# Dealing a mixture of experts between attention steps: a later and even deal, straight ScalarE code, and tokens turned by VectorE

## The chip, the cores and the metric

The kernel runs on one core of a Trainium2 chip. The metric is the time of one execution on the device in microseconds (us), as the median of several runs. One execution was also profiled; its trace is what the prediction reads. PE is TensorE, DVE VectorE, ACT ScalarE, POOL GpSimd, SP SyncE.

## The reference

Input x is 2 x 2048 tokens of 256 features, f32. It is normalized, and the result goes two ways: through attention (16 heads of 16 features over all 2048 tokens of a batch, then a smaller attention over channels), and through a layer of eight experts of which each token takes one.

```python
xn = _layernorm(x, axis=-1)
x = x + attention(xn, ...) + experts(xn, ...)

# token attention, for each batch and head:
qk = (x @ Wqk), v = (x @ Wv)                  # n = 2048, dh = 16
logits = (2.0 * dot - q2[..., :, None] - q2[..., None, :]) / sqrt(dh) * tau
out = softmax(logits) @ v

# experts: 8 of them, 256 -> 1024 -> 256
probs = softmax(xn @ router_W + router_b); top1 = argmax(probs)
h = relu(xn @ W1[e] + b1[e]); y = h @ W2[e] + b2[e]
out = probs[top1] * y[top1]
```

## The kernel before

The kernel has three parts. The first (to about 108 us of the span) normalizes, projects and routes. The last (from about 1334 us) gathers the experts' results, adds and runs the channel attention. Between them lies the loop that the change touches: 512 steps g, 16 for each of 32 pairs of batch and head. A step treats 128 keys against 2048 queries.

On PE a step is, in the order of the code: `logits(g+1)`, the expert units dealt to step g, then `values(g)`. `logits` (L1103) makes the logits block of the next step in two halves of two matmuls, each half in two PSUM banks of its own; a half may start when ACT has taken the same half of the block before (semaphore probs_ready). ACT takes each half with one exponential of 128x1024 (L981) into one of four buffers in SBUF. `values` (L1117) multiplies by the values of the head, four matmuls in four column strips, each recorded as two.

The experts' work hides in these steps. The routed tokens lie in DRAM in 39 tiles of 128 rows (x_slots), each tile for one expert. Per tile there are units: two x (the tokens are turned by a product with the unit matrix, L1143, one unit for each 128 features, after which DVE copies both from PSUM, L1000); for each of eight slices f of the hidden layer two h (L1154; after the second DVE adds the bias and takes the maximum with zero, L1006, "the h take"); and for each f one y (L1132; after the eighth DVE adds the bias of y, L1012, which frees the tile's slot). A unit is four matmuls in four column strips (eight records). x and h results go through a ring of two PSUM banks: the unit after the next may not begin until DVE has taken the bank (ring_taken).

`expert_plan` deals the units to the steps: x and h weigh 1, y weighs 2, together 1326. From START = 48 each step g may have dealt at most total * (g + 1 - START) // (LAST - 2 - START). A y may come one step after its h at the earliest, and the h of a tile one step after its x. If a unit isn't ready, the deal stops there for this step and the next one gets more.

SP's queue loads a tile's tokens, W1, b1, W2 and b2 (`load_tile`, L869) into one of three slots when the y of three tiles before is taken, and the stacked q and k of each head (`fill_stack`, L294 to L301) when the head before the last has used its buffer. The first three tiles are loaded at step 34. POOL's queue stores the results.

ACT's code is a loop of four steps (`four`, L966 to L981), steps 0 to 3 written out ahead of it: it loads the head's scale into a register at each pass, and works out the semaphore values it waits for in registers.

Of the kernel before, what the change touches and what calls it, by code (L numbers as in the profile page):

```python
# [46 lines left out]
def build(nc, x, Wqk_t, Wv_t, Wo_t, tau_t, Wqk_c, Wv_c, Wo_c, tau_c, ln1_w, ln1_b, ln2_w, ln2_b,  # L47
# [34 lines left out]
    with ExitStack() as ctx:  # L82
# [653 lines left out]
        START = 48  # L736
# [5 lines left out]
        TILE_DMAS = 5  # L742
# [13 lines left out]
        ring_taken = sem("ring_taken")  # L756
        y_ready = sem("y_ready")
# [4 lines left out]
        def expert_plan():  # L762

            WEIGHT = {"x": 1, "h": 1, "y": 2}
            firsts = []
            for n in range(SLOT_TILES):
                firsts += [("x", n, c) for c in range(KC)]
                firsts += [("h", n, f, c) for f in range(FC) for c in range(KC)]
            seconds = [("y", n, f) for n in range(SLOT_TILES) for f in range(FC)]
            total = sum(WEIGHT[u[0]] for u in firsts + seconds)  # L770
            steps, placed, done = [[] for _ in range(LAST)], {}, 0
            for g in range(START, LAST):
                due = min(total, total * (g + 1 - START) // (LAST - 2 - START))

                def ready(u):
                    if u[0] == "y":
                        return placed.get(("h", u[1], u[2], KC - 1), g) < g
                    if u[0] == "h":
                        return (placed.get(("x", u[1], KC - 1), g) < g
                                and (u[1] == 0 or ("y", u[1] - 1, u[2]) in placed))  # L780
                    return True
                while done < due:
                    pick = None
                    if seconds and ready(seconds[0]) and done + 2 <= due:
                        pick = seconds.pop(0)
                    elif firsts and ready(firsts[0]):
                        pick = firsts.pop(0)
                    elif seconds and ready(seconds[0]):
                        pick = seconds.pop(0)
                    if pick is None:  # L790
                        break
                    placed[pick] = g
                    steps[g].append(pick)
                    done += WEIGHT[pick[0]]
            assert done == total
            return steps

        def use_numbers():

            uses = {}  # L800
            for n in range(SLOT_TILES):
                for u in [("x", n)] + [("h", n, f) for f in range(FC)]:
                    uses[u] = len(uses)
            return uses
# [49 lines left out]
        with nc.Block() as block:  # L854
            @block.sync
            def _(sp):
# [5 lines left out]
                def load_tile(n):  # L862
# [7 lines left out]
                    get(xs[:, tt], x_slots[n * P:(n + 1) * P, :])  # L870
# [86 lines left out]
            def _(act):  # L957
# [7 lines left out]
                def four(q, route=False):  # L965
                    act.reg_load(head_scale, tau_bits[0:1, bass.ds(q, 1)])  # L966
# [20 lines left out]
                with act.Fori(1, LAST // DEEP) as q:  # L987
                    four(q)

            @block.vector  # L990
            def _(dve):
                nc.vector.memset(ps[:, AV], 0.0).then_inc(o_cleared, 1)

                def take_unit(u, use):

                    kind, n = u[0], u[1]
                    if kind == "x" and u[2] == KC - 1:
                        k = use[("x", n)]
                        dve.wait_ge(ring_ready, k + 1)
                        nc.vector.tensor_copy(xsT[:, n % SLOTS].rearrange("p c t -> p (c t)"), ps[:, bank(k), 0:KC * P]  # L1000
                                              ).then_inc(ring_taken, 1)
                    elif kind == "h" and u[3] == KC - 1:
# [80 lines left out]
                for g in range(LAST):  # L1083
                    if g % TB == 0 and g > 0:
                        turn_o(g // TB - 1)
                    for u in plan[g]:
                        take_unit(u, use)
                    if g % TB == 0 and g > 0:
# [3 lines left out]
            def _(pe):  # L1092
# [29 lines left out]
                def expert(u, use):  # L1122
# [14 lines left out]
                    if kind == "x":  # L1137
                        c, k = u[2], use[("x", n)]
                        if c == 0:
                            at_least(pe, ring_taken, k - 1)  # L1140
                            pe.wait_ge(tile_loaded[slot], 16 * TILE_DMAS * (n // SLOTS + 1))
                        for at in range(0, P, CW):
                            last = nc.tensor.matmul(ps[at:at + CW, bank(k), c * P:(c + 1) * P],  # L1143
                                                    xs[:, slot, c * P + at:c * P + at + CW],
                                                    ident[:, :], start=True, stop=True, tile_position=(0, at))
                    else:
                        f, c = u[2], u[3]
                        k = use[("h", n, f)]
                        if c == 0:
                            at_least(pe, ring_taken, k - 1)  # L1150
                            if f == 0:
                                pe.wait_ge(ring_taken, use[("x", n)] + 1)
                        for at in range(0, P, CW):
                            last = nc.tensor.matmul(ps[at:at + CW, bank(k), 0:P],  # L1154
                                                    w1s[:, slot, c, f * P + at:f * P + at + CW], xsT[:, slot, c],
                                                    start=(c == 0), stop=(c == KC - 1), tile_position=(0, at))
# [529 lines left out]
```

## Time and profile before

| | |
|---|---|
| runs | 1458.42, 1460.48, 1463.12 us, median 1460.48 |
| profiled execution | 1458.97 us, its span 1457.3 us |
| PE busy | 1386.4 us, 95% of the span |
| ACT busy | 1074.8 us, 74% |
| DVE busy | 391.0 us, 27% |
| exponentials L981 | 1024, 990.8 us busy |
| turning by PE, L1143 | 624 records, 29.0 us |
| DMA, queue of SP | 116440 packets, 45.1% of 16 engines |

A busy PE is not PE at its limit: its matmuls overlap, and their ends are modelled. What counts is the distance from one start to the next. The granted clock of PE is given in tenths or as a share of 2.4 GHz: 1.00 is 2.4 and 0.50 is 1.2 GHz.

### The profile page before, as it was taken

How to read it: one execution, taken by the hardware profiler on the slowest of the kernel's cores; microseconds unless marked ns; L12 is line 12 of the kernel's file. 1: busy time of each engine (PE TensorE's matmuls, PEld its weight loads, DVE VectorE, ACT ScalarE, POOL GpSimd, SP SyncE). 2: the span in 40 equal slices, each digit the busy share in tenths (PEclk: the TensorE clock that was granted, in tenths of full speed). 3: DMA queues.
4: the chain of work that ended last, by engine and by line, in shares of the span. 5: the costliest groups of instructions: out<-in, count | busy, mean ns of one | idle time of the engine just before them, and what ended most of it. 6: DMA issues, size and time to landing. Idle time of an engine off the chain costs nothing. (4 is left out here: it accounts for less than half of the span.)

```text
span 1457.3 us, 36958 instructions
## 1 busy us (share of the span) xinstructions
PE 1386.4 (95%) x15203; PEld 645.2 (44%) x15203; DVE 391.0 (27%) x971; ACT 1074.8 (74%) x1183; POOL 220.2 (15%) x311
## 2 busy tenths in 40 slices
PE   7999489999999999999999999999999999998978
PEld 5662123444444444444444444444444444444767
DVE  5764001111111111111111111111111111112987
ACT  5559378888888888888788888888878888885122
POOL 2110710010000001001000100100100010000870
PEclk9999689999999999999999999999999999999999
DMA  5679428445544533644544544554564464631433
GB/s 170 223 228 259 126 53 229 108 113 120 158 107 104 171 100 101 175 106 106 166 108 107 154 129 108 134 149 108 126 158 108 107 168 116 181 112 52 142 108 115
DMA packets 125670, 197.19 MB, mean 135 GB/s; under 512 B 22360, under 2 KB 91864, under 8 KB 122072
## 3 DMA queue, kind: packets, MB, share of 16 engines
q1 hardware_dynamic: 116440, 177.22, 45.1%
q0 software_dynamic: 9088, 17.84, 4.2%
q8 instruction: 118, 1.93, 0.6%
q14 instruction: 24, 0.20, 0.1%
HBM read 154.63 MB, written 36.08 MB: 131 GB/s over the span
## 5 line engine op out<-in xcount | busy, mean ns | idle before, releaser
L981 ACT ACTIVATE shared<-ps 128x1024 f32<-128x1024 f32 x1024 | 990.8, 1022 | 234.2 <-PE ps L1103 209.4
L1117 PE MATMUL ps<-shared,work 128*17 128x512 f32 x4096 | 539.2, 598 | 0.0
L1103 PE MATMUL ps<-mov,stat 52*128 52x512 f32 x2048 | 418.8, 472 | 36.3 <-ACT shared L981 18.1
L1103 PEld LDWEIGHTS ps<-mov,stat 52*128 52x128 f32 x2048 | 185.6, 185 | 534.7 <-ACT shared L981 455.0
L1006 DVE TENSOR_SCALAR work<-ps,work 128x128 f32<-128x128 f32 x312 | 109.4, 351 | 715.4 <-PE ps L1154 708.0
L1154 PE MATMUL ps<-work,XNW 128*32 128x128 f32 x4992 | 209.0, 275 | 0.5
L1132 PE MATMUL ps<-XNW,work 128*32 128x256 f32 x2496 | 199.4, 391 | 0.0
L1154 PEld LDWEIGHTS ps<-work,XNW 128*32 128x32 f32 x4992 | 137.2, 109 | 78.0 <-issue 34.1
L1117 PEld LDWEIGHTS ps<-shared,work 128*17 128x17 f32 x4096 | 112.1, 98 | 23.8 <-issue 13.8
L827 POOL DMA_DIRECT2D y_slots<-work x40 | 22.6, 564 | 489.0 <-DVE work L1012 484.7
L354 POOL TENSOR_TENSOR work<-V,bv 128x256 f32<-128x256 f32 x32 | 24.5, 767 | 465.9 <-PE ps L1117 465.9
L1132 PEld LDWEIGHTS ps<-XNW,work 128*32 128x32 f32 x2496 | 49.1, 108 | 86.0 <-issue 86.0
L822 POOL DMA_DIRECT2D a_turned<-work x128 | 62.8, 497 | 99.8 <-DVE work L852 96.5
L840 DVE STREAM_TRANSPOSE work<-ps 128x512 f32<-128x512 f32 x32 | 22.9, 717 | 150.8 <-PE ps L1117 146.0
L1315 ACT COPY late<-ps 128x512 f32<-128x512 f32 x16 | 8.6, 589 | 60.5 <-PE ps L1537 35.6
L940 POOL DMA_INDIRECT x_slots<-XNW,pos_u x32 | 31.1, 972 | 64.5 <-DVE pos_u L1074 55.1
L1012 DVE TENSOR_TENSOR work<-ps,early 128x256 f32<-128x256 f32 x39 | 16.5, 424 | 89.6 <-PE ps L1132 89.6
L1528 PE MATMUL ps<-wo,V 128*128 128x256 f32 x128 | 30.4, 394 | 6.0 <-DVE ps L1372 5.4
L1304 POOL DMA_INDIRECT shared<-y_slots,pos_u x32 | 32.0, 999 | 8.8 <-issue 8.8
L686 PE MATMUL ps<-early,shared 128*128 128x256 f32 x128 | 32.0, 407 | 0.0
L678 PE MATMUL ps<-shared,early 128*128 128x512 f32 x64 | 31.9, 644 | 0.0
L1609 PE MATMUL ps<-XNW,late 128*128 128x256 f32 x128 | 28.6, 380 | 1.1 <-DVE XNW L1475 1.1
(169 smaller groups left out, 676.1 us busy)
## 6 DMA issues: line engine op xcount, KB each, us to landing
XNW<-in_L_ffn_W_dram SPq DMA_DIRECT2D x78, 1024.0 KB, 7.1
stat<-q_parts SPq DMA_DIRECT2D x192, 128.0 KB
mov<-q_parts SPq DMA_DIRECT2D x192, 64.0 KB
xg<-in_L_attn_x_dram SPq DMA_DIRECT2D x16, 512.0 KB, 5.3
q_parts<-XNW SPq DMA_DIRECT2D x16, 512.0 KB, 5.6
y_slots<-work POOLq DMA_DIRECT2D x40, 128.0 KB, 2.2
x_slots<-work SPq DMA_DIRECT2D x1, 4992.0 KB, 16.4
early<-x_slots SPq DMA_DIRECT2D x39, 128.0 KB, 2.1
```

Source lines behind the costliest of these rows:

```text
L678: last = nc.tensor.matmul(ps[:, 3 + M], wqk[:, c, M * P:(M + 1) * P], zT[:, par, c], start=(c == 0), stop=(c == KC - 1))
L686: last = nc.tensor.matmul(ps[:, 5 + k, t * D:(t + 1) * D], zT[:, par, c, (2 * k + t) * P:(2 * k + t + 1) * P], wv[:, c], start=(c == 0), s ...
L822: nc.gpsimd.dma_start(a_turned[head * DH:(head + 1) * DH, j * 512:(j + 1) * 512], o_cols[32 * j:32 * j + DH]).then_inc(o_stored, 16)
L940: nc.gpsimd.indirect_dma_start(x_slots, bass.IndirectOffsetOnAxis(ap=pos_u[:, t:t + 1], axis=0), XN[:, t], None).then_inc(scattered, 16)
L981: nc.scalar.activation(probs[:, k, half * 1024:(half + 1) * 1024], ps[:, 2 * half:2 * half + 2].rearrange("p a b -> p (a b)"), ACT.Exp, sc ...
L1006: nc.vector.tensor_scalar(hT[:, f], ps[:, bank(k), 0:P], b1s[:, n % SLOTS, f:f + 1], 0.0, ALU.add, ALU.max).then_inc(ring_taken, 1)
L1103: last = nc.tensor.matmul(ps[:, 2 * half + r], stat[rows, hh, m * P:(m + 1) * P], mov[rows, hh, half * 512:(half + 1) * 512], start=True, ...
L1117: last = nc.tensor.matmul(ps[32 * j:32 * j + VW, AV], Vh[:, hh, m], probs[:, g % DEEP, j * 512:(j + 1) * 512], start=(m == 0), stop=(m == ...
L1132: ins = nc.tensor.matmul(ps[at:at + CW, Y, 0:D], hT[:, f, at:at + CW], w2s[:, slot, f], start=(f == 0), stop=(f == FC - 1), tile_position= ...
L1154: last = nc.tensor.matmul(ps[at:at + CW, bank(k), 0:P], w1s[:, slot, c, f * P + at:f * P + at + CW], xsT[:, slot, c], start=(c == 0), stop ...
L1304: nc.gpsimd.indirect_dma_start(YG[:, t], None, y_slots, bass.IndirectOffsetOnAxis(ap=pos_u[:, t:t + 1], axis=0)).then_inc(gathered, 16)
L1528: last = nc.tensor.matmul(ps[:, 2 + k, t * D:(t + 1) * D], AT[:, b, c, cols], wo[:, c], start=(c == 0), stop=(c == KC - 1))
```

## The change

Three things at once. The deal starts at step 92 and has no x units, so 1248 units fall on 418 steps, three each. ACT's code is a loop for steps 4 to 47 alone and written out after that, with the waits as constants, and the scale is loaded once a head. The tokens of a tile come by four DMAs, each for 32 partitions, so that each 32x32 block needs only to be turned in its place; one DVE transposition (`turn_x`) does that for all 16 blocks, behind the h takes of the step of the tile before's y(FC - 3), and for the first tile at step 91.

```diff
-        START = 48
+        START = 92
+        LOOPED = 3 * TB
-        TILE_DMAS = 5
+        TILE_DMAS = 8
+        QUADS = 4
+        QUAD = P // QUADS
...
-            WEIGHT = {"x": 1, "h": 1, "y": 2}
+            WEIGHT = {"h": 1, "y": 2}
...
-                firsts += [("x", n, c) for c in range(KC)]
-                firsts += [("h", n, f, c) for f in range(FC) for c in range(KC)]
+                for f in range(FC):
+                    firsts += [("h", n, f, c) for c in range(KC)]
...
-                        return (placed.get(("x", u[1], KC - 1), g) < g
-                                and (u[1] == 0 or ("y", u[1] - 1, u[2]) in placed))
-                    return True
+                        return u[1] == 0 or ("y", u[1] - 1, u[2]) in placed
...
-                    get(xs[:, tt], x_slots[n * P:(n + 1) * P, :])
+                    rows = x_slots[n * P:(n + 1) * P, :].rearrange("(t c) (k a r) -> a c k t r", c=QUAD, k=KC, r=QUAD)
+                    for a in range(QUADS):
+                        get(xs[a * QUAD:(a + 1) * QUAD, tt].rearrange("c (k t r) -> c k t r", k=KC, t=QUADS), rows[a])
...
-                    act.reg_load(head_scale, tau_bits[0:1, bass.ds(q, 1)])
+                    if not isinstance(q, int) or q % (TB // DEEP) == 0:
+                        act.reg_load(head_scale, tau_bits[0:1, bass.ds(q, 1)])
...
-                with act.Fori(1, LAST // DEEP) as q:
+                with act.Fori(1, LOOPED // DEEP) as q:
+                    four(q)
+                for q in range(LOOPED // DEEP, LAST // DEEP):
                     four(q)
...
+                def turn_x(n):
+
+                    dve.wait_ge(tile_loaded[n % SLOTS], 16 * TILE_DMAS * (n // SLOTS + 1))
+                    nc.vector.transpose(xsT[:, n % SLOTS].rearrange("p c t -> p (c t)"), xs[:, n % SLOTS]
+                                        ).then_inc(x_turned, 1)
...
-                    if kind == "x" and u[2] == KC - 1:
-                        k = use[("x", n)]
-                        dve.wait_ge(ring_ready, k + 1)
-                        nc.vector.tensor_copy(xsT[:, n % SLOTS].rearrange("p c t -> p (c t)"), ps[:, bank(k), 0:KC * P]
-                                              ).then_inc(ring_taken, 1)
...
+                    if g == START - 1:
+                        turn_x(0)
...
                         take_unit(u, use)
+                        if u[0] == "y" and u[2] == FC - 3 and u[1] + 1 < SLOT_TILES:
+                            turn_x(u[1] + 1)
...
-                    if kind == "x":
-                        c, k = u[2], use[("x", n)]
-                        if c == 0:
-                            at_least(pe, ring_taken, k - 1)
-                            pe.wait_ge(tile_loaded[slot], 16 * TILE_DMAS * (n // SLOTS + 1))
...
+                    if c == 0:
+                        at_least(pe, ring_taken, k - 1)
+                        if f == 0:
                             pe.wait_ge(tile_loaded[slot], 16 * TILE_DMAS * (n // SLOTS + 1))
+                            pe.wait_ge(x_turned, n + 1)
```

The order of PE around the second tile's beginning, before. L1103 are logits, L1117 values, L1132 y, L1143 x and L1154 h units (four matmuls each):

```order
L1132 MATMUL ps<-XNW,work 32x256 x4
L1143 MATMUL ps<-ident,early 32x128 x4
L1117 MATMUL ps<-shared,work 17x512 x4
L1103 MATMUL ps<-mov,stat 128x512 x4
L1143 MATMUL ps<-ident,early 32x128 x4
L1117 MATMUL ps<-shared,work 17x512 x4
L1103 MATMUL ps<-mov,stat 128x512 x4
L1154 MATMUL ps<-work,XNW 32x128 x20
L1117 MATMUL ps<-shared,work 17x512 x4
```

The second x unit has a step for itself, and the next step gets five h units. The same engine in the new program, in its second, third and fourth step with experts; the same lines are now L1111 (logits), L1125 (values), L1140 (y) and L1153 (h):

```order
L1111 MATMUL ps<-mov,stat 128x512 x4
L1140 MATMUL ps<-XNW,work 32x256 x4
L1153 MATMUL ps<-work,XNW 32x128 x4
L1125 MATMUL ps<-shared,work 17x512 x4
L1111 MATMUL ps<-mov,stat 128x512 x4
L1153 MATMUL ps<-work,XNW 32x128 x12
L1125 MATMUL ps<-shared,work 17x512 x4
L1111 MATMUL ps<-mov,stat 128x512 x4
L1140 MATMUL ps<-XNW,work 32x256 x4
L1153 MATMUL ps<-work,XNW 32x128 x4
```

A step now holds one y and one h, or three h; of the 418 steps six hold one y alone.

ACT in its loop, before: the third and the fourth step of a pass.

```order
L977 ISA
L39 REGISTER_ALU [waits logits_ready]
L981 ACTIVATE shared<-ps 128x1024 [waits av_done]
L977 REGISTER_ALU
L981 ACTIVATE shared<-ps 128x1024 [waits logits_ready]
L977 ISA
L981 ACTIVATE shared<-ps 128x1024 [waits av_done,logits_ready]
L977 REGISTER_ALU
L981 ACTIVATE shared<-ps 128x1024 [waits logits_ready]
```

In the first three steps of a pass the first exponential's wait for the logits stands on a register instruction, in the fourth on the exponential. ACT in the new program, where one head ends and the next begins:

```order
L982 ACTIVATE shared<-ps 128x1024 [waits av_done,logits_ready]
L982 ACTIVATE shared<-ps 128x1024 [waits logits_ready]
L967 TENSOR_LOAD tau_x
L982 ACTIVATE shared<-ps 128x1024 [waits av_done,logits_ready]
L982 ACTIVATE shared<-ps 128x1024 [waits logits_ready]
```

From step 48 on every exponential has its waits on itself, and no register instruction is left between two steps.

DVE around the turn of the second tile, before and in the new program (L1006, now L1010, are h takes; L1012, now L1016, the take of y):

```order
L1006 TENSOR_SCALAR work<-ps,work 128x128 [waits ring_ready] x8
L1000 COPY work<-ps 128x256 [waits ring_ready]
L1012 TENSOR_TENSOR work<-ps,early 128x256 [waits y_ready]
L1006 TENSOR_SCALAR work<-ps,work 128x128 [waits ring_ready] x2
L840 STREAM_TRANSPOSE work<-ps 128x512 [waits av_done,o_ready]
```

```order
L1010 TENSOR_SCALAR work<-ps,work 128x128 [waits ring_ready] x2
L1000 STREAM_TRANSPOSE work<-early 128x256 [waits tile_loaded1]
L1010 TENSOR_SCALAR work<-ps,work 128x128 [waits ring_ready] x3
L1016 TENSOR_TENSOR work<-ps,early 128x256 [waits y_ready]
L1010 TENSOR_SCALAR work<-ps,work 128x128 [waits ring_ready] x6
```

The copy waited for PE's x units; the transposition waits for the tile's loads and stands before the last three h takes of the tile ahead.

## Rows read from the trace of the kernel before

**Rows 1.** Stretches: length, L1103 busy on PE and PEld (count), granted clock, DMA.
```profile
192.23:195.22 2.99, 1.22 (x5) 0.50 (x5) 0.50 0.00 0
213.48:241.72 28.24, 13.44 (x58) 5.22 (x58) 1.00 0.95 283
241.72:1331.10 1089.38, 367.41 (x1848) 165.68 (x1849) 1.00 0.48 125
```

**Rows 2.** Timeline of ACT, steps without experts: start, us, what, [idle before, releaser].
```profile
228.41 3.77 ACT L981 ACTIVATE shared<-ps 128x1024 f32<-128x1024 f32 x4 [0.27 <-PE ps L1103]
232.44 3.78 ACT L981 ACTIVATE shared<-ps 128x1024 f32<-128x1024 f32 x4 [0.26 <-PE ps L1103]
```

**Rows 3.** Timeline of PE, starts of five full steps and of the next.
```profile
444.74 0.73 PE L1103 MATMUL ps<-mov,stat 52*128 52x512 f32 x4
...
447.05 0.74 PE L1103 MATMUL ps<-mov,stat 52*128 52x512 f32 x4
...
449.37 0.81 PE L1103 MATMUL ps<-mov,stat 52*128 52x512 f32 x4
...
451.75 0.74 PE L1103 MATMUL ps<-mov,stat 52*128 52x512 f32 x4
...
454.06 0.81 PE L1103 MATMUL ps<-mov,stat 52*128 52x512 f32 x4
...
456.44 0.50 PE L1103 MATMUL ps<-mov,stat 52*128 52x512 f32 x2
```

**Rows 4.** Timeline of ACT in the same five steps.
```profile
445.28 1.94 ACT L981 ACTIVATE shared<-ps 128x1024 f32<-128x1024 f32 x2 [0.50 <-PE ps L1103]
447.68 1.94 ACT L981 ACTIVATE shared<-ps 128x1024 f32<-128x1024 f32 x2 [0.46 <-PE ps L1103]
449.99 1.94 ACT L981 ACTIVATE shared<-ps 128x1024 f32<-128x1024 f32 x2 [0.38 <-PE ps L1103]
452.38 1.94 ACT L981 ACTIVATE shared<-ps 128x1024 f32<-128x1024 f32 x2 [0.44 <-PE ps L1103]
454.61 1.94 ACT L981 ACTIVATE shared<-ps 128x1024 f32<-128x1024 f32 x2 [0.29 <-PE ps L1103]
```

**Rows 5.** Timeline of PE: a step of one y, then one of three h.
```profile
512.86 0.73 PE L1103 MATMUL ps<-mov,stat 52*128 52x512 f32 x4
...
514.95 1.03 PE L1103 MATMUL ps<-mov,stat 52*128 52x512 f32 x4
...
517.56 0.73 PE L1103 MATMUL ps<-mov,stat 52*128 52x512 f32 x4
```

**Rows 6.** Timeline of PE: two x units and the values behind them.
```profile
436.32 0.62 PE L1143 MATMUL ps<-ident,early 128*32 128x128 f32 x16
436.76 1.04 PE L1117 MATMUL ps<-shared,work 128*17 128x512 f32 x8
```

**Rows 7.** Groups of DVE by line: busy us, mean ns, idle us before them.
```profile
L852 DVE STREAM_TRANSPOSE work<-work 128x512 f32<-128x512 f32 x32 | 22.8, 712 | 1.1
L1000 DVE COPY work<-ps 128x256 f32<-128x256 f32 x39 | 16.5, 422 | 30.2 <-PE ps L1143 29.3
```

**Rows 8.** Timeline of SP: a tile's load, first, second and last issue.
```profile
579.69 0.33 SPq L869 DMA_DIRECT2D early<-x_slots  x1
580.21 0.41 SPq L869 DMA_DIRECT2D XNW<-in_L_ffn_W_dram  x1
...
581.82 2.47 SPq L869 DMA_DIRECT2D early<-in_L_ffn_b_dram  x1
```

**Rows 9.** DMA from 579 to 600 us: SP's queue (packets, MB, share); b2's landing (us).
```profile
q1 hardware_dynamic: 2244, 3.59, 66.3%
...
early<-in_L_ffn_b_dram SPq DMA_DIRECT2D x1, 128.0 KB, 12.9
```

**Rows 10.** Waits of SP's queue: us in total, times, longest.
```profile
SPq L866 <- DVE work L1012: 409.5, 30, 25.2
```

More of the change, by code:

```diff
@@ L756, in build @@
         ring_taken = sem("ring_taken")
+        x_turned = sem("x_turned")
         y_ready = sem("y_ready")
@@ L798, in use_numbers @@
         def use_numbers():
[L800 to L804, printed above, removed]
+            return {("h", n, f): n * FC + f for n in range(SLOT_TILES) for f in range(FC)}
         def step_of(plan, unit):
@@ L992, in _ @@
                 nc.vector.memset(ps[:, AV], 0.0).then_inc(o_cleared, 1)
+                def turn_x(n):
+                    dve.wait_ge(tile_loaded[n % SLOTS], 16 * TILE_DMAS * (n // SLOTS + 1))
+                    nc.vector.transpose(xsT[:, n % SLOTS].rearrange("p c t -> p (c t)"), xs[:, n % SLOTS]
+                                        ).then_inc(x_turned, 1)
                 def take_unit(u, use):
                     kind, n = u[0], u[1]
-                    if kind == "x" and u[2] == KC - 1:
-                        k = use[("x", n)]
-                        dve.wait_ge(ring_ready, k + 1)
-                        nc.vector.tensor_copy(xsT[:, n % SLOTS].rearrange("p c t -> p (c t)"), ps[:, bank(k), 0:KC * P]
-                                              ).then_inc(ring_taken, 1)
-                    elif kind == "h" and u[3] == KC - 1:
+                    if kind == "h" and u[3] == KC - 1:
                         f = u[2]
@@ L1136, in expert @@
                         return
-                    if kind == "x":
-                        c, k = u[2], use[("x", n)]
-                        if c == 0:
-                            at_least(pe, ring_taken, k - 1)
-                            pe.wait_ge(tile_loaded[slot], 16 * TILE_DMAS * (n // SLOTS + 1))
[L1142 to L1156, printed above, removed]
+                    f, c = u[2], u[3]
+                    k = use[("h", n, f)]
+                    if c == 0:
+                        at_least(pe, ring_taken, k - 1)
+                        if f == 0:
+                            pe.wait_ge(tile_loaded[slot], 16 * TILE_DMAS * (n // SLOTS + 1))
+                            pe.wait_ge(x_turned, n + 1)
+                    for at in range(0, P, CW):
+                        last = nc.tensor.matmul(ps[at:at + CW, bank(k), 0:P],
+                                                w1s[:, slot, c, f * P + at:f * P + at + CW], xsT[:, slot, c],
+                                                start=(c == 0), stop=(c == KC - 1), tile_position=(0, at))
                     if c == KC - 1:
```

## The prediction

> **What bounds the kernel now.** I read the stretches first, then the timelines of PE and ACT inside them, step by step. A step g is: logits(g+1) on PE (four matmuls of L1103, in two halves), the expert units dealt to g, then the value product of g (L1117); ACT takes the two halves of each logits block with one exponential each (L981). A step's length is the distance from one start of L1103 to the next. [rows 1] gives the means: 14 steps without expert work take 28.24 us, 2.017 us each; the 462 steps from the first expert step (1848 matmuls of L1103, four a step) take 1089.38 us, 2.358 us each. These 462 steps are three quarters of the span, and the change lies in them alone.
>
> Without expert work ACT and PE wait for each other in turn. In [rows 2] four exponentials run without a break for 3.77 us, then ACT is idle 0.26 us until PE has made the next logits; one such round is 232.44 - 228.41 = 4.03 us, two steps.
>
> With expert work PE is never idle, yet a step of the same work has two lengths. The starts in [rows 3] are 2.31, 2.32, 2.38, 2.31 and 2.38 us apart, all with three units. The reason is in [rows 4]. The second half of the next logits needs the banks that the second exponential is reading. That exponential ends at start + 1.94 us: 447.22, 449.62, 451.93, 454.32. Against the L1103 start that follows it (447.05, 449.37, 451.75, 454.06) this is 0.17, 0.25, 0.18 and 0.26 us late, and the steps that begin there are 2.32, 2.38, 2.31 and 2.38 us long. So an end up to 0.18 us after the start costs nothing, and one at 0.25 us costs 0.07 us.
>
> Who sets the lateness? ACT starts its first exponential 0.54 to 0.55 us after L1103 in the first and last of the five steps, and 0.62 to 0.63 us after it in the three between ([rows 3, 4]). Those two are the fourth of a round of ACT's loop: as the order of ACT shows, there the wait for the logits stands on the exponential itself, in the other three on a register instruction ahead of it. The loop's form of wait thus costs 0.08 us a step. The lateness of the next step is 0.63 + 1.94 - length: after a 2.31 step 0.26, so the next is 2.38; after 2.38 it is 0.19, so the next is 2.31. That is the alternation.
>
> Uneven steps cost more. In [rows 5] a step with one y alone is 2.09 us long, but the next, three units, takes 2.61 us: 4.70 for five units, as long as two full steps with six.
>
> **The change, part by part.**
>
> Transposition off PE. 78 x units go (624 records of L1143). Two take 436.76 - 436.32 = 0.44 us [rows 6], so 78 take 17.2 us of PE time. This is no term of its own: with 1248 units in place of 1326, three a step, the experts fit in 418 full steps instead of 462 steps, and the deal starts at 92 instead of 48.
>
> 44 more steps without expert work (48 to 91). In the loop's form 2.017 us each [rows 1]. Straight code shortens ACT's wake once in a round of two steps, by the 0.08 us above: (4.03 - 0.08) / 2 = 1.975 us. Bounds: 2.017 if nothing is gained, 1.83 if ACT ran without any break (3.77 us for four less 1.94 us for two, [rows 2, 4]). I take 1.975, the row next to it being the short wake of [rows 4]: 44 x 1.975 = 86.9 us.
>
> 418 steps of three units (6 of them only y, each followed by a full one). Now every wake is short: lateness 0.54 + 1.94 - 2.31 = 0.17 us, below the 0.18 at which [rows 3, 4] still show a step of 2.31. Every step should therefore repeat at 2.31 us: 418 x 2.31 = 965.6 us.
>
> Sum: 86.9 + 965.6 = 1052.5 us in place of 1089.38, a gain of 36.9 us.
>
> What is added, and what hides it. The DVE transposition of 128x256 replaces a copy of 0.42 us; it costs between that and the 0.71 us of one twice as wide [rows 7]. I take 0.42, the row of the same size; 39 of either are no load on an engine that is busy 27% of the span. On DVE the turn for tile n+1 stands behind the h takes of the step of y(n, 5), and in DVE's queue the later h takes, on which PE's ring of two banks hangs, stand behind it: at most 0.71 us, while the y that needs such a take comes a step later, and PE's next bank is the other one. PE's first h of a tile now names three semaphores (ring, load, turn); it comes two steps, 4.6 us, after the step that releases the turn. An extra wait may put the weight load behind by what [rows 3] show as the longer step, 0.07 us: 39 x 0.07 = 2.7 us at worst, none if it is issued early as the others are. I take none and keep 2.7 for the range.
>
> The tokens come as 1024 packets of 128 bytes for a tile, in place of 128 of 1 KB. SP issues three more DMAs: 0.33 us was one, the x piece with its 256 rows is nearest to W1's 256, 0.41 us [rows 8], so 4 x 0.41 - 0.33 = 1.3 us more. On the wires 896 more packets: nothing if bytes alone count, and, at the mean of this queue (66.3% of 16 engines for 21 us over 2244 packets, 99 ns, [rows 9]), 896 x 99 / 16 = 5.5 us. A tile's loads land by 581.82 + 12.9 = 594.7, 15.0 us after the first issue [rows 8, 9]. The slot is free after y(n, 7), and the turn of tile n+3 comes 18 steps later in the new deal: 41.6 us. 15.0 + 1.3 + 5.5 = 21.8 us, so 19.8 us are left, and the cost is nothing. Queued behind the longer issue on SP are the stack loads of the next head, due 16 steps (37 us) later.
> The Trainium skill (DMA: Bandwidth & Descriptors, Specifications) speaks against this part: transfers under 512 B fall below line rate and are read, changed and written back. By it the pieces would cost nearer to the upper end than to nothing; the sum would be the same by either, as long as the 19.8 us hold.
>
> SP's order, POOL's and the three tiles loaded at step 34 stay as they are; ACT's scale is loaded once a head, behind an exponential that is already running.
>
> **The rivals.**
>
> A. The short wake does nothing in full steps, which stay at the mean of 2.31 and 2.38, 2.345 us, or at the measured mean of 2.358. Then 44 x 2.017 + 418 x 2.345 to 2.358 = 1069.0 to 1074.4 us, a gain of 15 to 20 us: 1440 to 1445 us. For it: other waits may set the longer step. Against it: the 2.32 us step in [rows 3] that follows a 2.31 one and a short wake, where a long wake gives 2.38 each time.
>
> B. Tiles come late, so that DVE waits in its queue with the h takes behind it, and PE with it. It decides from 19.8 us on; each us beyond costs up to 36 us, for the 36 tiles loaded while the experts run. At 1 us late the gain is gone (1460 us), at 2 us the kernel takes 1495 us. Against it: SP waits 30 times for y with 409.5 us in all [rows 10], so loads are not held up by SP.
>
> C. The clock. PE rests in the 44 added steps. At the lower level a step without experts takes 2.99 us at a granted 0.50 [rows 1]; 44 x 2.99 + 965.6 = 1097.2 us, 7.8 us more than before: 1468 us. Against it: the 14 steps in [rows 1], the same work, ran at a granted clock of 1.00.
> By the Trainium skill (TensorE: Matmul & The Clock Gate, Part 1: The HAM clock gate) the clock is throttled unless activity releases it, so a more idle PE is the way to lose it; by that rule rival C would be the result, and the trace speaks against it for this amount of rest.
>
> **How the numbers follow.** The profiled execution took 1458.97 us, 0.1% below the median of the three runs, 1460.48. 1458.97 - 36.9 = 1422.1; on the median's scale 1423.6, and I predict 1423.5 us. The forecast's own bounds: 1.83 in the empty steps takes off 6.4 us, and 2.30 in the full ones 4 more; 2.7 for waits and 1.8 for empty steps at 2.017 put on 4.5: 1413 to 1428.
> Chances: forecast 0.72; A 0.17; B 0.06 (two thirds of it past the gain); C 0.03; something unforeseen that eats the gain 0.02. The range reaches to A, since the forecast alone holds less than 8 in 10: 1413 to 1446. Faster by over 0.3% (which is what a measurement here can tell from no change): 0.72 + 0.17 = 0.89; within 0.3%: 0.04; slower: 0.07.
>
> **What would show it.** The new profile has no L1143; the distance from the first expert matmul to the last falls to some 966 us; the steps ahead of it, 48 to 91, are 1.975 us long; in full steps ACT starts 0.54 us after the logits each time, the second exponential ends 0.17 us after the next start, and the starts are 2.31 us apart with no alternation. Steps that still alternate show rival A. DVE idle before the turn with a DMA as its releaser shows B, a granted clock of 0.5 between 242 and 330 us shows C. I am wrong if PE waits for x_turned, or if full steps settle at another length than 2.31.

## The result, and the profile after

Over ten runs each the kernel before has a median of 1455.71 us (1452.97 to 1463.12) and the changed one 1417.99 us (1415.84 to 1421.32). The ratio is 0.9734 [0.9714, 0.9753]: 37.7 us less by the medians. The profiled execution took 1415.01 us, its span is 1413.3 us.

The stretch of 462 steps on which the prediction rests, from the start of step 48 to the start of step 510, in the windows of the changed kernel (length, L1111 busy on PE and on PEld, the weight loads of PE, with counts, granted clock, DMA share, GB/s):

```profile
233.36:320.25 86.89, 42.79 (x177) 16.38 (x178) 1.00 0.28 46
320.25:1286.04 965.79, 308.05 (x1673) 155.17 (x1673) 1.00 0.53 137
233.36:1286.04 1052.68, 350.84 (x1849) 171.55 (x1849) 1.00 0.51 130
```

This answers to [rows 1]. Before, the same 462 steps took 1089.38 us; now they take 1052.68 us, 36.7 us less. The first row holds the 44 steps 48 to 91 without expert work: 86.89 / 44 = 1.975 us each. The second holds the 418 steps with it: 965.79 / 418 = 2.3105 us each. The granted clock is 1.00 in both.

In the steps without experts ACT runs four exponentials without a break, and its idle time ahead of them, 0.26 us in [rows 2], is now 0.16 us (timeline of ACT):

```profile
279.44 3.79 ACT L982 ACTIVATE shared<-ps 128x1024 f32<-128x1024 f32 x4 [0.16 <-PE ps L1111]
283.40 3.78 ACT L982 ACTIVATE shared<-ps 128x1024 f32<-128x1024 f32 x4 [0.17 <-PE ps L1111]
287.34 3.79 ACT L982 ACTIVATE shared<-ps 128x1024 f32<-128x1024 f32 x4 [0.16 <-PE ps L1111]
```

A round of two steps is 3.96 and 3.94 us long, against 4.03.

Full steps no longer alternate. The timeline of PE, starts of the logits, which answers to [rows 3]:

```profile
445.24 0.74 PE L1111 MATMUL ps<-mov,stat 52*128 52x512 f32 x4
...
447.56 0.74 PE L1111 MATMUL ps<-mov,stat 52*128 52x512 f32 x4
...
449.88 0.74 PE L1111 MATMUL ps<-mov,stat 52*128 52x512 f32 x4
...
452.19 0.73 PE L1111 MATMUL ps<-mov,stat 52*128 52x512 f32 x4
...
454.50 0.73 PE L1111 MATMUL ps<-mov,stat 52*128 52x512 f32 x4
```

And of ACT in the same steps, which answers to [rows 4]:

```profile
445.79 1.94 ACT L982 ACTIVATE shared<-ps 128x1024 f32<-128x1024 f32 x2 [0.37 <-PE ps L1111]
448.11 1.94 ACT L982 ACTIVATE shared<-ps 128x1024 f32<-128x1024 f32 x2 [0.38 <-PE ps L1111]
450.42 1.94 ACT L982 ACTIVATE shared<-ps 128x1024 f32<-128x1024 f32 x2 [0.37 <-PE ps L1111]
452.73 1.94 ACT L982 ACTIVATE shared<-ps 128x1024 f32<-128x1024 f32 x2 [0.37 <-PE ps L1111]
```

The starts are 2.31 to 2.32 us apart, ACT begins 0.54 to 0.55 us behind each, and the second exponential ends at 447.73, 450.05 and 452.36, 0.17 us behind the next start each time. Where before a long and a short step took turns, each step now repeats the one ahead of it.

The groups, waits and page rows of what the change adds: DVE's turn (busy us, mean ns, idle us before), SP's wait for a free slot, the waits of PE and of its weight loads for ACT in the 462 steps (us, times, longest), and SP's DMA queue (packets, MB, share of 16 engines):

```profile
L1000 DVE STREAM_TRANSPOSE work<-early 128x256 f32<-128x256 f32 x39 | 16.7, 428 | 0.0
```
```profile
SPq L864 <- DVE work L1016: 374.0, 34, 19.8
```
```profile
PEld ps L1111 <- ACT shared L982: 388.2, 485, 0.9
...
PE ps L1111 <- ACT shared L982: 3.8, 21, 0.2
```
```profile
q1 hardware_dynamic: 153256, 177.22, 47.4%
```

DVE never stands idle ahead of a turn, so no tile came late. PE's own waits in the 462 steps are this one row, 3.8 us. The weight loads wait for ACT ahead of the logits, 388.2 us (390.3 before), beside a PE that is busy. Neither PE nor its weight loads wait for DVE.

The two profiled executions differ by 1458.97 - 1415.01 = 44.0 us, more than the 36.7 us of the stretch. Of the rest 8.4 us lie ahead of it (it begins at 233.36 us, before at 241.72), and behind it the changed kernel takes 1.1 us longer. The order of work ahead of step 48 is the same in both. Part of the 8.4 us is scatter: the kernel with the expert units ahead of the logits, profiled twice below, reaches this point at 233.5 and at 238.3 us. But 4.7 us of them lie in the steps 16 to 47 (92.0 us, before 96.8), and there eight profiles of kernels with the turn and with straight code from step 48 take 92.0 to 93.1 us, the kernel with the turn alone 96.7. Why these steps differ is open. The medians, 37.7 us apart, leave 1 us for all that lies outside the stretch.

### The profile page after: what moved, and what is told of

Its sections match the earlier page's. It is cut to its first block and busy times, and to the rows that moved or that the text cites. A ratio compares the mean times of both kernels' runs of the same rounds, so it can differ in the third digit from the quotient of the medians.

```text
span 1413.3 us, 34427 instructions
## 1 busy us (share of the span) xinstructions
PE 1348.7 (95%) x14579; PEld 633.4 (45%) x14579; DVE 388.2 (27%) x971; ACT 1073.6 (76%) x1183; POOL 222.0 (16%) x311
## 5 line engine op out<-in xcount | busy, mean ns | idle before, releaser
L1125 PE MATMUL ps<-shared,work 128*17 128x512 f32 x4096 | 539.8, 599 | 0.0
L1111 PE MATMUL ps<-mov,stat 52*128 52x512 f32 x2048 | 402.6, 459 | 32.1 <-ACT shared L982 24.0
L1111 PEld LDWEIGHTS ps<-mov,stat 52*128 52x128 f32 x2048 | 191.4, 185 | 515.5 <-ACT shared L982 459.9
L1010 DVE TENSOR_SCALAR work<-ps,work 128x128 f32<-128x128 f32 x312 | 109.3, 350 | 659.4 <-PE ps L1153 650.5
L1153 PE MATMUL ps<-work,XNW 128*32 128x128 f32 x4992 | 214.6, 275 | 0.0
L1140 PE MATMUL ps<-XNW,work 128*32 128x256 f32 x2496 | 199.4, 391 | 0.0
L1153 PEld LDWEIGHTS ps<-work,XNW 128*32 128x32 f32 x4992 | 142.5, 110 | 79.7 <-issue 27.1
L1125 PEld LDWEIGHTS ps<-shared,work 128*17 128x17 f32 x4096 | 107.6, 98 | 27.1 <-issue 24.2
L1140 PEld LDWEIGHTS ps<-XNW,work 128*32 128x32 f32 x2496 | 49.1, 108 | 80.1 <-issue 80.1
L1016 DVE TENSOR_TENSOR work<-ps,early 128x256 f32<-128x256 f32 x39 | 16.6, 424 | 92.9 <-PE ps L1140 92.9
L1527 PEld LDWEIGHTS ps<-wo,V 128*128 128x128 f32 x128 | 25.5, 204 | 10.6 <-DVE ps L1371 6.0
```

The source lines that it names most:

```text
L1010: nc.vector.tensor_scalar(hT[:, f], ps[:, bank(k), 0:P], b1s[:, n % SLOTS, f:f + 1], 0.0, ALU.add, ALU.max).then_inc(ring_taken, 1)
L1111: last = nc.tensor.matmul(ps[:, 2 * half + r], stat[rows, hh, m * P:(m + 1) * P], mov[rows, hh, half * 512:(half + 1) * 512], start=True, ...
L1125: last = nc.tensor.matmul(ps[32 * j:32 * j + VW, AV], Vh[:, hh, m], probs[:, g % DEEP, j * 512:(j + 1) * 512], start=(m == 0), stop=(m == ...
L1140: ins = nc.tensor.matmul(ps[at:at + CW, Y, 0:D], hT[:, f, at:at + CW], w2s[:, slot, f], start=(f == 0), stop=(f == FC - 1), tile_position= ...
L1153: last = nc.tensor.matmul(ps[at:at + CW, bank(k), 0:P], w1s[:, slot, c, f * P + at:f * P + at + CW], xsT[:, slot, c], start=(c == 0), stop ...
L1527: last = nc.tensor.matmul(ps[:, 2 + k, t * D:(t + 1) * D], AT[:, b, c, cols], wo[:, c], start=(c == 0), stop=(c == KC - 1))
```

## The experiments

The theory to be tested, L for lateness: a step takes f + max(0, lateness - 0.18), where f is PE's own time, 1.645 us and 0.222 us for each expert unit, so 2.31 for three units and 2.09 for two (a y counts as two); the lateness is the time from the logits to the first exponential (0.54 us in straight code and in the fourth step of a pass of the loop, 0.63 in its other three) plus 1.94 us for two exponentials, less the length of the step before. What a short step saves, the next one then pays back. The stretch named below is always that of the 462 steps.

**Undoing ACT's straight code.**

```diff
-        LOOPED = 3 * TB
+        LOOPED = LAST
```

> The changed kernel with ACT's loop kept for all 512 steps; deal and turning as changed. Theory L (a step is lengthened by what the second exponential ends later than 0.18 us after the next start, and the loop's wait adds 0.08 us to that): steps 48 to 91 go from 1.975 to 2.017 us, full steps alternate again between 2.31 and 2.38 us with ACT starting 0.62 us after the logits in three of four; stretch of 462 steps 1071 us in place of 1052.7, so about 18 us slower than the changed kernel (some 1436 us). Rival P (PE's own work alone sets full steps, the shorter steps come from dealing them evenly): full steps stay at 2.31, only 2 us slower (1420 us).

Measured: 1433.92 us, ratio 0.9864 [0.9847, 0.988]; the stretch takes 1069.83 us. The alternation is back (timeline of PE):

```profile
444.36 0.73 PE L1111 MATMUL ps<-mov,stat 52*128 52x512 f32 x4
...
446.67 0.82 PE L1111 MATMUL ps<-mov,stat 52*128 52x512 f32 x4
...
449.06 0.73 PE L1111 MATMUL ps<-mov,stat 52*128 52x512 f32 x4
...
451.37 0.81 PE L1111 MATMUL ps<-mov,stat 52*128 52x512 f32 x4
...
453.76 0.73 PE L1111 MATMUL ps<-mov,stat 52*128 52x512 f32 x4
```

Starts 2.31, 2.39, 2.31, 2.39 us apart, ACT 0.625 us behind the logits in the median step. The straight code is worth 17.1 us of the 36.7, through the wake of one instruction. By rival P it would have been 2 us.

**Undoing the start at step 92.**

```diff
-        START = 92
+        START = 48
```

> The changed kernel with the deal from step 48 in place of 92: the same 1248 units on 462 steps, 2.70 a step, so that steps of two and of three units are mixed. Theory L: what a step of two units saves is given back by the next, since two steps in a row can't take less than their PE work and the exponentials allow; the stretch of 462 steps takes 1066 us in place of 1052.7, 14 us slower than the changed kernel (1432 us). Rival P: steps cost 1.645 us and 0.222 us a unit, the PE time that lies idle in steps 48 to 91 is used, 462 x 1.645 + 1248 x 0.222 = 1037 us, 16 us faster than the changed kernel (1402 us).

Measured: 1429.83 us, ratio 0.9834 [0.9818, 0.9851]; the stretch takes 1065.78 us. The 1248 units are now dealt from step 48 on, and 138 of the 462 steps hold two units in place of three. The timeline of PE, a step with two (one y), the step behind it, and the next:

```profile
449.58 0.73 PE L1111 MATMUL ps<-mov,stat 52*128 52x512 f32 x4
...
451.68 0.94 PE L1111 MATMUL ps<-mov,stat 52*128 52x512 f32 x4
...
454.20 0.73 PE L1111 MATMUL ps<-mov,stat 52*128 52x512 f32 x4
```

The short step takes 2.10 us, the full one behind it 2.52 us: 4.62 us for five units, as long as two full steps with six. In the full one the logits themselves take 0.94 us in place of 0.73: their second half stands waiting for the banks that the second exponential still reads (it ends at 452.06 us, 0.38 behind the logits' start). So every unit saved in a step of its own is given back. By theory L a step and the one behind it together take 0.54 + 1.94 - 0.18 = 2.30 us and the PE work of the second: 4.61 us here, and 3.95 for two steps without experts. A saving stays only where the step behind is short as well, as in such a row of steps.

**ACT's straight code alone, in the kernel before.**

```diff
+        LOOPED = 3 * TB
...
-                with act.Fori(1, LAST // DEEP) as q:
+                with act.Fori(1, LOOPED // DEEP) as q:
+                    four(q)
+                for q in range(LOOPED // DEEP, LAST // DEEP):
                     four(q)
```

> The kernel before with ACT's code written out from step 48 and nothing else changed (turning on PE, 1326 units from step 48). Theory L: full steps go to 2.31 us where no short step stands before them, the pairs of a short and a long step stay; 15 us faster than before (1441 us). Rival P: no faster than before by more than 1 us, since PE has the same work.

Measured: 1440.09 us, ratio 0.9905 [0.9877, 0.9933]; the stretch takes 1074.61 us, 14.8 us less, and ACT starts 0.542 us behind the logits. The largest of the three parts so works without the other two.

**The start at step 92 alone, in the kernel before.**

```diff
-        START = 48
+        START = 92
```

> The kernel before with the deal from step 92 and nothing else changed: 1326 units on 418 steps, 3.17 a step, ACT in its loop. Theory L: 44 steps at 2.017 us, then 418 steps of some 2.42 us; the stretch takes about 6 us longer than before (1462 us). Rival P: PE's idle time in 44 steps is lost in full, 44 x (2.017 - 1.645) = 16 us slower than before (1472 us). A rival by which evenness is all: 418 steps at 2.345 + 0.17 x 0.222 = 2.383 us, 8 us faster than before.

Measured: 1454.56 us, ratio 1.001 [0.9993, 1.0026], which is no change. The stretch takes 1093.62 us, 4.2 us more (windows):

```profile
233.80:322.53 88.73, 42.27 (x176) 16.37 (x176) 1.00 0.27 42
322.53:1327.42 1004.89, 322.24 (x1673) 147.98 (x1674) 1.00 0.51 132
233.80:1327.42 1093.62, 364.51 (x1849) 164.35 (x1850) 1.00 0.49 124
```

With the 78 x units still on PE there are 1326 units for 418 steps, 3.17 a step; 2.404 us a step. Theory L expected some 6 us more, its rivals 16 us more and 8 us less, so it comes nearest; what it misses here is said behind the table below. The run does show that the later start is no gain of its own: it needs the room that the turn on DVE makes.

**The turn on DVE alone**, with its pieces and its new deal of units, from step 48, and ACT in its loop (the part with `turn_x` is cut short):

```diff
-            WEIGHT = {"x": 1, "h": 1, "y": 2}
+            WEIGHT = {"h": 1, "y": 2}
...
-                    get(xs[:, tt], x_slots[n * P:(n + 1) * P, :])
+                    for a in range(QUADS):
+                        get(xs[a * QUAD:(a + 1) * QUAD, tt].rearrange("c (k t r) -> c k t r", k=KC, t=QUADS), rows[a])
...
+                def turn_x(n):
```

> The kernel before with the turning alone taken from PE to DVE: deal from step 48 (1248 units in place of 1326), ACT in its loop. Theory L: 78 units less, but steps of two units give back what they save at the loop's longer wake: stretch 1078 us against 1089.4 before, 11 us faster than before (1444 us). Rival P: 78 x 0.222 = 17 us faster (1438 us).

Measured: 1442.02 us, ratio 0.9897 [0.988, 0.9913]; the stretch takes 1077.60 us, 11.8 us less. PE lost 78 units of 0.222 us, 17.3 us, and kept a gain of 11.8.

The seven combinations that ran, by their 462 steps (only straight code with the later start, without the turn, did not run):

| ACT straight | turn on DVE | start 92 | us | against before |
|---|---|---|---|---|
| no | no | no | 1089.38 | |
| yes | no | no | 1074.61 | -14.8 |
| no | yes | no | 1077.60 | -11.8 |
| no | no | yes | 1093.62 | +4.2 |
| yes | yes | no | 1065.78 | -23.6 |
| no | yes | yes | 1069.83 | -19.6 |
| yes | yes | yes | 1052.68 | -36.7 |

The later start is worth +4.2 us alone, -7.8 behind the turn, -13.1 behind both. Three parts that alone give -22.4 us together give -36.7: the turn brings the work down to what 418 steps hold at three units, and the short wake lets these steps repeat at 2.31.

Theory L can be added up step by step, with the units that each step was dealt and 0.54 or 0.63 us from the logits to the first exponential. For the four kernels of the table with the turn it gives 1078.3, 1066.0, 1070.9 and 1052.5 us in the table's order, where 1077.60, 1065.78, 1069.83 and 1052.68 were measured; the steps without experts are among them. For the three kernels with x units it gives 1087.3, 1072.1 and 1089.3 us, and they take 2.0, 2.5 and 4.3 us more. The theory lacks a term there. In 12, 12 and 23 steps that hold four or more h and x units, the ring of two banks runs full: PE's weight loads wait for an h take, and the step is 0.24 us longer than the theory has it (waits of the kernel before in the 462 steps, then of the one with the later start alone):

```profile
PEld ps L1154 <- DVE work L1006: 3.7, 12, 0.3
```
```profile
PEld ps L1154 <- DVE work L1006: 6.4, 21, 0.3
...
PEld ps L1143 <- DVE work L1006: 0.6, 2, 0.3
```

The changed kernel has no such step. That is some 3 us of its gain, which the prediction's account of the kernel before did not name.

**The tokens in one DMA.** Rows of 1 KB as they lie in memory, 128 packets a tile in place of 1024 and one issue in place of four. The blocks then do not lie where the turn wants them, so the experts get mixed up tokens and the result is wrong; the work on the engines is the same, and only the time counts.

```diff
-        TILE_DMAS = 8
+        TILE_DMAS = 5
...
-                    for a in range(QUADS):
-                        get(xs[a * QUAD:(a + 1) * QUAD, tt].rearrange("c (k t r) -> c k t r", k=KC, t=QUADS), rows[a])
+                    get(xs[:, tt], x_slots[n * P:(n + 1) * P, :])
```

> The changed kernel with a tile's tokens brought by one DMA of 128 rows of 1 KB, as before the change, and then turned on DVE all the same; the blocks do not lie where the turn wants them, so the experts get mixed up tokens and only the time counts. If the pieces are hidden, as the 19.8 us left for a tile say: within 1 us of the changed kernel, stretch 1052.7 us. If the four DMAs of 128-byte pieces cost on the path (rival: late tiles, contention with the loads of the stacks), this kernel is faster by that, 0.1 us a tile or more, 4 us.

Measured: 1415.14 us, ratio 0.9722 [0.9692, 0.9751]; the stretch takes 1052.34 us, 0.3 us less. SP's queue, and SP's wait for a free slot:

```profile
q1 hardware_dynamic: 116440, 177.22, 45.7%
```
```profile
SPq L864 <- DVE work L1014: 427.3, 34, 22.0
```

The pieces cost the span nothing. Their price shows on engines that have time: with the pieces SP waits 53 us less for slots (374.0 against 427.3), as it issues for longer, and the DMA engines move more packets. What these cost is read from the packet records of the changed kernel's trace: 39,936 packets of 128 bytes take 12.7 ns each, 508 us of engine time in all, where the 4992 packets of 1 KB in their place, at the 50.6 ns of that size, would take 253 us. The queue's shares are too coarse for this: the kernel before and this one move the same 116,440 packets, and their shares (45.1% and 45.7%) still differ by some 170 us of engine time.

**Taking the lateness away by splitting the logits.** If the second half of the logits comes late, an expert unit between the halves should hide it. Tried from step 92 and from step 48:

```diff
-                        logits(g + 1)
+                        logits(g + 1, (0,))
+                        if units:
+                            expert(units[0], use)
+                            units = units[1:]
+                        logits(g + 1, (1,))
...
-                    for u in plan[g]:
+                    for u in units:
```

> The changed kernel with the deal from step 92 as changed, and the first expert unit of a step between the two halves of the logits. Theory L: full steps are at PE's own 2.31 us already, so only the five pairs with a step of one y gain, 0.2 us each: stretch 1051 to 1053 us, 1416 to 1418 us in all. Rival: the later second half delays the exponential and with it the value product, full steps get longer by up to 0.2 us, 418 x 0.2 = 84 us slower.

> The changed kernel with the deal from step 48 (2.70 units a step), and on PE the first expert unit of a step put between the two halves of the logits, so that the second half is due 0.22 us (h first) or 0.44 us (y first) later. Theory L: that takes the lateness of the second exponential off the path, a step of two units then keeps what it saves, and the stretch of 462 steps follows PE's work alone: 462 x 1.645 + 1248 x 0.222 = 1037 us, against 1065.8 for the same deal without it and 1052.7 for the changed kernel; about 1402 us in all. Rival R (the two-unit steps are held up by something else, the ring or DVE's takes): pairs of 2.09 and 2.52 us stay, stretch 1066 us, 1430 us in all.

Measured: 1554.27 us from step 92, ratio 1.0665 [1.0647, 1.0684], and 1557.67 us from step 48, ratio 1.0694 [1.0669, 1.072]. Every expectation missed: it is a loss of some 136 us against the changed kernel, far beyond any that was expected. A full step takes 2.65 us in place of 2.31. The kernel split from step 92, timelines of PE and of its weight loads (PEld):

```profile
600.39 0.50 PE L1111 MATMUL ps<-mov,stat 52*128 52x512 f32 x2
600.82 0.43 PE L1153 MATMUL ps<-work,XNW 128*32 128x128 f32 x8
601.17 0.50 PE L1111 MATMUL ps<-mov,stat 52*128 52x512 f32 x2
601.61 0.65 PE L1153 MATMUL ps<-work,XNW 128*32 128x128 f32 x16
602.07 1.04 PE L1125 MATMUL ps<-shared,work 128*17 128x512 f32 x8
603.04 0.50 PE L1111 MATMUL ps<-mov,stat 52*128 52x512 f32 x2
```
```profile
600.39 0.19 PEld L1111 LDWEIGHTS ps<-mov,stat 52*128 52x128 f32 x2 [0.85 <-ACT shared L982]
600.82 0.16 PEld L1153 LDWEIGHTS ps<-work,XNW 128*32 128x32 f32 x8 [0.24 <-issue]
601.17 0.19 PEld L1111 LDWEIGHTS ps<-mov,stat 52*128 52x128 f32 x2 [0.20 <-issue]
601.60 0.38 PEld L1153 LDWEIGHTS ps<-work,XNW 128*32 128x32 f32 x16 [0.25 <-issue]
601.96 0.23 PEld L1125 LDWEIGHTS ps<-shared,work 128*17 128x17 f32 x8
```

The same two views of the changed kernel:

```profile
445.91 0.86 PE L1153 MATMUL ps<-work,XNW 128*32 128x128 f32 x24
446.59 1.04 PE L1125 MATMUL ps<-shared,work 128*17 128x512 f32 x8
```
```profile
445.24 0.41 PEld L1111 LDWEIGHTS ps<-mov,stat 52*128 52x128 f32 x4 [0.85 <-ACT shared L982]
445.91 0.59 PEld L1153 LDWEIGHTS ps<-work,XNW 128*32 128x32 f32 x24 [0.26 <-issue]
446.49 0.23 PEld L1125 LDWEIGHTS ps<-shared,work 128*17 128x17 f32 x8
```

The half, the unit, the half and the two units take 0.43, 0.35, 0.44 and 0.46 us, 1.68 in all. In the changed kernel the same work, four logits matmuls and three h, takes 446.59 - 445.24 = 1.35 us: 0.33 us less. The tile shapes tell two kinds of product apart: 52*128 for the logits, 128*32 and 128*17 for all the others. Where the kind stays, the next weight load runs ahead of its matmul (that of the values at 446.49, the matmul at 446.59). Where it changes, the load begins only with the matmul: 445.24, 445.91, and four times in the split, 600.39, 600.82, 601.17 and 601.60. The split makes four changes in a step in place of two, at some 0.17 us for each added one, of which the load that no longer runs ahead is about 0.1. ACT is idle 0.62 to 0.71 us a step here, so it is PE that is longer.
The Trainium skill (TensorEngine Tiling, Tiling Modes) has a rule that bears on it: a change of the tiling mode, not of the tile alone, drains TensorE. The rows agree in sign; how the 0.17 us divide between a drain and the late load, these runs don't separate.

The split does not test whether the lateness can be hidden. The second exponential now ends 0.08 us ahead of the next logits, and a step with two units keeps its saving, 2.41 us against 2.65, with no long step behind it. But 2.41 us is longer than the 2.30 us below which lateness begins to count, so theory L gives the same without the split. A price that I had not counted came first, and the question stays open.

**The expert units ahead of the logits.** The same two changes of shape a step, another order: units, logits, values.

```diff
                 for g in range(LAST):
+                    for u in plan[g]:
+                        expert(u, use)
                     if g + 1 < LAST:
...
-                    for u in plan[g]:
-                        expert(u, use)
                     values(g)
```

> The changed kernel with all expert units of a step put ahead of the logits on PE, in place of behind them; deal from step 92. The split kernels took 2.65 us for a full step in place of 2.31. Theory S (what costs is each change on PE between logits and another kind of product, two a step as changed, four when split): here there are two a step as in the changed kernel, full steps stay within 0.05 us of 2.31, stretch 1053 to 1074 us. Rival T (only the change from a unit to logits is dear, and the value product right behind the logits waits for the exponential): 0.13 us for a unit ahead of logits and 0.11 for logits ahead of values, by the rows of the split kernel, full steps 2.55 us, stretch about 1153 us.

> The kernel with the units ahead of the logits once more, timed in rounds. Its stretch was 1048.9 us against 1052.7. If that is all there is to it, 4 us (0.3%) faster than the changed kernel, 0.971 of the kernel before; if the 1408 us of the single run hold, 0.968.

> The changed kernel once more, beside the two below on one chip: 0.973 of the kernel before, stretch 1052 to 1054 us.

Measured: 1408.48 us in the single run; over five runs 1413.54 us, ratio 0.9692 [0.9669, 0.9715], beside the unchanged new kernel with 1418.18 us, ratio 0.9736 [0.9712, 0.976]. The stretch takes 1048.85 and 1048.68 us against 1052.68. One step (timeline of PE, the single run):

```profile
601.58 0.73 PE L1111 MATMUL ps<-mov,stat 52*128 52x512 f32 x4
602.25 1.05 PE L1125 MATMUL ps<-shared,work 128*17 128x512 f32 x8
603.12 0.61 PE L1140 MATMUL ps<-XNW,work 128*32 128x256 f32 x8
603.55 0.40 PE L1153 MATMUL ps<-work,XNW 128*32 128x128 f32 x8
603.88 0.74 PE L1111 MATMUL ps<-mov,stat 52*128 52x512 f32 x4
```

A step is 2.30 us long, as expected where only the number of changes of shape counts and not which product stands next to the logits; a step of 2.55 us was the other side. That bears out the reading of the split as far as it counts changes. The stretch is 3.7 to 4.0 us shorter in all three profiles with this order, while both profiles of the changed kernel have 1052.68: that much is shown. By whole runs the two intervals overlap by 0.0003, so the 4.6 us between the medians are likely, not shown. Why a step takes 0.01 us less was not looked into.

**More straight code, on top of that order**, from step 16 in place of 48:

```diff
-        LOOPED = 3 * TB
+        LOOPED = TB
```

> The same with ACT's code written out from step 16 in place of 48. Theory L: the undisturbed steps between 24 and 48 go from 2.017 to 1.975 us, 1 us in all, less than the runs differ by; the steps 16 to 23, where ACT and PE stand still for other reasons, stay as they are. A rival: the standstills there come from the loop's code being fetched, then some 10 us of them go.

Measured: 1408.55 us, ratio 0.9673 [0.9652, 0.9694]. The interval overlaps with that of the order alone, so the two are not told apart by whole runs. The 32 steps 16 to 47 take 90.3 us in place of 92.1, and the 462 steps 1048.96 us. The wake alone would give 32 x (2.017 - 1.975) = 1.3 us of these 1.8; a cost of the loop of 10 us is not seen.

## Why the prediction was right, and where it was not

**The bound.** Right. The step is set by the lateness rule: undoing the straight code brings the alternation of [rows 3, 4] back, 2.31 and 2.39, and uneven steps pay back what they save (2.10 and then 2.52), as [rows 5] had it. Added up step by step, the rule comes within 1.1 us of the stretch in all four kernels with the turn.

**The 44 steps without experts.** 1.975 us taken, 1.975 measured. The bound of 1.83 was not reached: 0.12 to 0.18 us of idle time are left to ACT in each round.

**The 418 full steps.** 2.31 taken, 2.3105 measured. The lateness was to be 0.17 and is 0.170 in the median step. Five pairs whose first step has one y alone take 2.09 and 2.53 us, 4.62 a pair, so that counting them as full steps was right too (the sixth of the prediction is step 510, behind the stretch).

**The sum over the stretch.** 1052.5 us predicted, 1052.68 measured. The two terms of the sum held; the prices of what is hidden did not all hold:

- *SP's issue of a piece was undersized.* I took 0.41 us from W1's issue in [rows 8], the row with the same number of packets. An issue of a piece takes 0.61 us in the middle (SP's line; min, median, max in ns):

```profile
L867 SPq DMA_DIRECT2D early<-x_slots x156: 566/612/1660, 208.2 to 1216.9; - x156
```

  So a tile costs SP 4 x 0.61 - 0.33 = 2.1 us more, not 1.3. The number of packets alone thus does not set it. SP had 374.0 us of waiting to spare for slots alone, and the span did not notice.
- *The packets* were priced far too high at the upper end. I took 99 ns, the mean of a queue that holds packets of up to 8 KB; those of 128 bytes take 12.7 ns and those of 1 KB 50.6, so a tile costs (1024 x 12.7 - 128 x 50.6) / 16 = 0.4 us more, near the lower of the two ends, 0 and 5.5 us. The Trainium skill (DMA: Bandwidth & Descriptors, Specifications) has transfers under 512 B below line rate; the records agree, as a byte takes twice as long in a packet of 128 bytes as in one of 1 KB, but the cost that I drew from this, nearer to the upper end, was not seen. Neither end would have moved the sum.
- *The turn* takes 428 ns where 0.42 us was taken [rows 7], hidden on DVE. *The extra semaphore* ahead of a tile's first h costs nothing that shows: the 39 steps with such an h take 2.310 us in the median, all full steps 2.311.

**The total** is where the number missed, by 5.5 us: 1423.5 predicted, 1417.99 measured, within the range. The step that failed is the base: I put the sum on the scale of 1460.48 us, the median of three runs, and over ten runs before takes 1455.71. That is 4.8 of the 5.5 us. The gain by the medians is 37.7 us against 36.9.

**The rivals.** A (the short wake does nothing in full steps) falls: straight code alone takes 14.8 us off the stretch, and undoing it puts 17.1 back. B (tiles late) falls: DVE is never idle ahead of a turn, and one whole DMA in place of the pieces changes the stretch by 0.3 us. C (the clock) falls: the granted clock is 1.00 in the 44 added steps without experts.

## What to carry to other kernels

Where two engines wait for each other in turn, write down the length of a step as a function of the one ahead (here f + max(0, lateness - 0.18)): it tells that a unit saved in a single step between full ones is lost in the next, and that 0.08 us of wake can be worth 17 us. Count the parts of a change together as well as apart: here the later start gains nothing alone, and 13 us behind the other two. And before moving a product in between two others on PE, compare the tile shapes in the trace and count how often they change in a step.

## What the runs showed of the hardware that was not expected

A wait of ACT that stands on a register instruction ahead of the exponential lets it start 0.63 us behind the logits (median of such steps), one on the exponential itself 0.54, also in the fourth step of a pass of the same loop: 0.08 us, in each of the kernels above. Beside this, the Trainium skill (Advanced Engine Details and Errata, Miscellaneous Facts) has 50 to 100 ns for a sequencer that reads a semaphore's value; the measured difference lies in that span, though no run here shows that it is this reading which takes the time.

Two more changes between 52*128 and 128*32 products cost PE 0.33 us a step, 139 us of the stretch (1191.57 against 1052.68), with no wait on a semaphore that the profile shows. A packet of 128 bytes takes 12.7 ns of one DMA engine, where an eighth of one of 1 KB takes 6.3, while an issue of 256 such packets from SP costs 0.61 us, where one of W1, also of 256 rows, took 0.41 [rows 8].
